# Where SyncE issues the ten DMAs that copy the video table: one between every two table slices, or all behind the last slice

## The chip, the cores and the metric

The kernel runs on one core of one Trainium2 chip. The metric is the device time of one launch in microseconds; the number shown is the median of three runs. The core has five engines with an instruction queue each: TensorE (PE, with its weight loads as PEld), VectorE (DVE), ScalarE (ACT), GpSimd (POOL) and SyncE (SP), which only issues DMAs here. All DMAs, whoever issues them, run on the core's 16 DMA engines. Memory of the device is called DRAM below, the on-chip buffer SBUF, and the accumulator of TensorE PSUM.

## What is computed

A recommender scores 512 requests, each with a history of 200 videos. Sizes: tables of V = 12500 rows of E = 64 floats (6 for the user, 8 for the item, 4 for the context), hidden sizes 256 and 128 of the attention net, 1664 features, deep layers of 512, 256 and 256.

```
hist_emb = item_emb[0][hist_ids]                       # 512 x 200 x 64: the video table
attn_in  = concat([q, hist_emb, q - hist_emb, q * hist_emb])
score    = mlp3(attn_in, A1, a1, A2, a2, A3, a3)       # per history entry
w        = softmax(where(mask, score, -1e9)) * mask; w = w / sum(w)
hist_att    = (w * hist_emb).sum(1)
author_pool = mean_pool(item_emb[1][hist_author_ids], mask)
tag_pool    = mean_pool(item_emb[7][hist_tag_ids], mask)
base  = concat([18 categorical embeddings, 3 small dense nets,
                hist_att, author_pool, tag_pool, tv * hist_att, tv - hist_att])
xl    = three cross layers over base
deep  = mlp3(base, D1, d1, D2, d2, D3, d3)
y     = concat([xl, deep]) @ Wh + bh
```

## The kernel before

The 512 requests are paired (request s with s + 256) and worked off in 16 **blocks** of 16 pairs. Block 0 is written out; the other blocks run in loops. In a block TensorE takes eight steps, p = 0 to 7, of two pairs each: first layer (L522), one-hot products that count author and tag ids (L534), second layer (L559), third layer (L568).

**The video table and its gathers.** The history rows of a block come by indirect DMA, issued by GpSimd at L410: 25 chunks (c = 0 to 24) of 128 history entries, twice each (one for either request of a pair), so 50 gathers of 128 rows of 256 bytes per block, 800 in all. TensorE turns them by transposes (L510, group g is chunks 4g to 4g + 3) and ScalarE writes them to `embT` (L807). The buffer `emb` holds one block: the gathers of group g of block b + 1 wait (`emb_t`) until group g of block b has been turned. In block 0, groups 0 and 1 are turned ahead of the steps, group 2 in step 1, 3 in step 2, 4 in step 4, and so on to 6. The gathers of blocks 0 and 1 read the input `item_emb[0]`. Those from block 2 on read `spare`, a copy of that table in a DRAM tensor of the kernel's own, and GpSimd waits for it (`pool.wait_ge(copied, 16 * (NCOPY + 2))`) between its last gather of block 1 and its first of block 2. After block 15 GpSimd issues a load of part of D1 (L438) and 68 gathers of the categorical rows.

**The copy.** SyncE issues it: `copy_rest` is two small DMAs (L337, L338: the last 212 rows and 128 repeats of the last row), `copy_rows(n)` is one of eight DMAs of 1536 rows, 384 KB (L332), from DRAM to DRAM. I call the eight copy 0 to copy 7. All ten count up `copied`.

**The table slices.** The author table (`item_emb[1]`) and the tag table (`item_emb[7]`) are brought into SBUF in block 0, in 14 **slices** of 448 KB, 0 to 13, seven for each table (L355; the last slice of either table has a second, small DMA at L359). There are three slots for them, in the half of `embT` that block 0 doesn't use. Each slice is split into three bf16 parts in `parts`: ScalarE rounds it (`first_part`, L784, which waits for the slice), VectorE subtracts (`residual`, L1038), ScalarE rounds again (`second_part`, L789), VectorE subtracts again (`third_part`, L1044). Slice n can be issued when `third_part(n - 3)` is done, since it takes its slot; slices 6 and 13 wait for a memset behind it (`tab_zero`). These pieces stand among the work of block 0: in step p, ScalarE has `first_part(2p + 3)` and `first_part(2p + 4)` between a ReLU of the first layer and the ReLU of the second (L832), so an unlanded slice holds up L832 and with it TensorE's next L559.

**SyncE's queue** in block 0 is slices 0 to 8; the two DMAs that move the first four rows of scores (`Sc<-srow`, L374, waits for ScalarE's L843 in step 2); slices 9 to 12; the scores of step 4; slice 13; the rest of the scores. ScalarE's next write to `srow` waits for the move before it. The lines that set the order:

```
for n in range(n0, n1):                      # load_slices(n0, n1)
    if COPY0 < n <= COPY0 + NCOPY:
        copy_rows(n - COPY0 - 1)
    if n == COPY0:
        copy_rest()
```

with COPY0 = 3 and NCOPY = 8: `copy_rest` stands ahead of slice 3, copy 0 ahead of slice 4, and so on to copy 7 ahead of slice 11.

Of the kernel before, what the change touches and what calls it, by code (L numbers as in the profile page):

```python
# [36 lines left out]
def recommender(nc, user_cat, user_num, ctx_cat, ctx_num, hist_ids, author_ids, tag_ids, hist_mask,  # L37
# [44 lines left out]
    with ExitStack() as ctx:  # L82
# [207 lines left out]
        SOFT = 15  # L290
        NCOPY = 8
        CROWS = V // (NCOPY * P) * P
        COPY0 = 3


        KNUM, KATT, KPOOL, KMIX = F_NUM // P, F_ATT // P, F_POOL // P, F_MUL // P
# [5 lines left out]
        @block.sync  # L302
        def _(sp):
            sp.dma_start(hid_i.rearrange("c (g p) -> c g p", p=P),
                         hist_ids.rearrange("b l -> (b l)").rearrange("(g c p) -> c g p", c=GR, p=P)
                         ).then_inc(ld_hid, 16)
            for t, off in ((user_cat, 0), (item_cat, NU), (ctx_cat, NU + NI)):
                sp.dma_start(cat_i[:, :, off:off + t.shape[1]],
                             t.rearrange("(q p) f -> p q f", p=P)).then_inc(ld_cat, 16)

            for h in range(2):
                sp.dma_start(A1d[E * h:E * h + E, :, :], A1.rearrange("(f e) n -> e f n", e=E)).then_inc(ld_w, 16)
            sp.dma_start(A2s[:, :, :], A2.rearrange("(k p) m -> p k m", p=P)).then_inc(ld_w, 16)
            for t, src in enumerate((author_ids, tag_ids)):
                sp.dma_start(ids_i[t].rearrange("p (q l) -> p q l", l=L),
                             src.rearrange("(q p) l -> p q l", p=P)).then_inc(ld_ids, 16)
            sp.dma_start(msk_i.rearrange("p (q l) -> p q l", l=L),
                         hist_mask.rearrange("(q p) l -> p q l", p=P)).then_inc(ld_ids, 16)
            def load_mask(b):
                for h in range(2):  # L320
                    r0 = HALF * h + PB * b
                    sp.dma_start(mrow[PB * h:PB * h + PB, :],
                                 hist_mask[r0:r0 + PB, :] if isinstance(b, int) else hist_mask[bass.ds(r0, PB), :]
                                 ).then_inc(ld_mrow, 16)

            load_mask(0)

            sp.wait_ge(ld_vec, 16 * N_VEC)
            sp.wait_ge(ld_ids, 48)
            def copy_rows(n):  # L330
                r = slice(CROWS * n, CROWS * (n + 1))
                sp.dma_start(spare[r, :].rearrange("(p b) e -> p (b e)", p=P),  # L332
                             item_emb[0, r, :].rearrange("(p b) e -> p (b e)", p=P)).then_inc(copied, 16)

            def copy_rest():
                r = slice(CROWS * NCOPY, V)
                sp.dma_start(spare[r, :], item_emb[0, r, :]).then_inc(copied, 16)  # L337
                sp.dma_start(spare[V:V + P, :], item_emb[0, V - 1:V, :].to_broadcast([P, E])).then_inc(copied, 16)  # L338

            def load_slices(n0, n1):  # L340
                for n in range(n0, n1):
                    if COPY0 < n <= COPY0 + NCOPY:
                        copy_rows(n - COPY0 - 1)
                    if n == COPY0:
                        copy_rest()
                    dst = slot[n % 3]
                    g0 = SG * (n % NSL)
                    rows = item_emb[(1, NI - 1)[n // NSL], 2 * P * g0:min(2 * P * (g0 + SG), V), :]
                    full = rows.shape[0] // (2 * P)
                    rest = rows.shape[0] - 2 * P * full  # L350
                    if rest:
                        sp.wait_ge(tab_zero, n // NSL + 1)
                    elif n >= 3:
                        sp.wait_ge(tab_sub, half2(n - 3))
                    sp.dma_start(dst[:, 0:2 * full, :].rearrange("p (g b) e -> p g (b e)", b=2),  # L355
                                 rows[0:2 * P * full, :].rearrange("(g p b) e -> p g (b e)", p=P, b=2)
                                 ).then_inc(ld_tab[n], 16)
                    if rest:
                        sp.dma_start(dst[0:rest // 2, 2 * full:2 * full + 2, :].rearrange("p b e -> p (b e)"),  # L359
                                     rows[2 * P * full:, :].rearrange("(p b) e -> p (b e)", b=2)  # L360
                                     ).then_inc(ld_tab[n], 16)


            SLICES = (9, 13, NS2)
            load_slices(0, SLICES[0])

            def move_scores(b, first):
                if not first:
                    sp.wait_ge(soft, SOFT * (b - 1) + 7)
                    load_mask(b)  # L370
                for n in range(4):
                    sp.wait_ge(srow_ok, 4 * b + n + 1)
                    for h in range(2):
                        sp.dma_start(Sc[PB * h + 4 * n:PB * h + 4 * n + 4, :],  # L374
                                     srow[0:97:32, L * h:L * h + L]).then_inc(sc_moved[n], 16)
                    if first and n < 2:
                        load_slices(SLICES[n], SLICES[n + 1])

            move_scores(0, True)
            with sp.Fori(1, NBLK) as b:  # L380
                move_scores(b, False)


            sp.wait_ge(pl_ok, 2 * Q)
            sp.dma_start(D1l, D1[P * KE:, :].rearrange("(k p) n -> p k n", p=P)).then_inc(ld_late, 16)
            sp.dma_start(D2s, D2.rearrange("(k p) n -> p k n", p=P)).then_inc(ld_late, 16)
            sp.dma_start(D3s, D3.rearrange("(k p) n -> p k n", p=P)).then_inc(ld_late, 16)
            sp.dma_start(wh2, Wh[FEAT:, :].rearrange("(a n) o -> a (n o)", a=1).to_broadcast([P, H3])).then_inc(ld_late, 16)
            sp.wait_ge(finT_ok, 1)
            sp.dma_start(out.rearrange("(q p) -> q p", p=P), finT).then_inc(out_ok, 16)  # L390
            sp.wait_ge(out_ok, 16)
# [924 lines left out]
```

## Time and profile before

| | |
|---|---|
| median of 3 runs | 1175.31 us (1174.6 to 1176.07) |
| the profiled execution: its time, its span | 1180.25 us, 1178.4 us |
| TensorE busy | 1048.2 us, 89% of the span |
| GpSimd busy | 846.1 us, 72% |
| ScalarE busy | 755.8 us, 64% |
| VectorE busy | 621.0 us, 53% |

Times in the rows are microseconds from the start of the span. "Busy" of GpSimd at L410 is the time in which it writes one gather's descriptors; the gather itself runs on the DMA engines afterwards. "Landing" is the time from the issue of a DMA until it has finished. The DMA share is the mean busy share of the 16 DMA engines.

### The profile page before, as it was taken

Reading aid. Unit: us, or ns where it says so; the run is one execution under the profiler, and the core shown is the slowest. Engines: PE = TensorE matmul, PEld = TensorE weight load, DVE = VectorE, ACT = ScalarE, POOL = GpSimd, SP = SyncE. Lnnn points to the kernel's source line nnn. Section 1 sums busy time; section 2 is a strip of 40 time slices with the busy share of each in tenths; the row PEclk is TensorE's granted clock in tenths of the full one; section 3 lists DMA queues with packets and bytes.
Section 4 is the critical chain, followed back from the end, with each engine's and each line's share of the span. In section 5 each row is a group of like instructions: output and inputs, shape, how many; then the busy total and the mean of one; then the engine's idle time right before and its main releaser. Section 6 shows DMA issues by size and latency. Waiting matters only on the chain.

```text
span 1178.4 us, 24486 instructions
## 1 busy us (share of the span) xinstructions
PE 1048.2 (89%) x7362; PEld 706.0 (60%) x7362; DVE 621.0 (53%) x1749; ACT 755.8 (64%) x1812; POOL 846.1 (72%) x883
## 2 busy tenths in 40 slices
PE   2433379999999999999999999999999999999898
PEld 1322146676667666766676667666766667666543
DVE  6442255646574656464646564656565655665311
ACT  2544278757775877576767776778667776786111
POOL 6777247777777777777777777777777777777770
PEclk9966579999999999999999999999999999999999
DMA  8989842111111111111111111111111111115640
GB/s 143 52 80 79 72 92 27 29 29 29 31 29 29 29 30 29 28 30 30 30 28 28 30 29 29 28 31 29 28 30 29 29 27 30 28 29 72 128 27 3
DMA packets 52459, 47.71 MB, mean 40 GB/s; under 512 B 19233, under 2 KB 36866, under 8 KB 52178
## 3 DMA queue, kind: packets, MB, share of 16 engines
q0 software_dynamic: 28240, 29.94, 21.5%
q1 hardware_dynamic: 21994, 15.81, 4.7%
q8 instruction: 75, 1.23, 0.5%
q14 instruction: 78, 0.64, 0.2%
q10 hardware_dynamic: 2072, 0.10, 0.1%
HBM read 45.37 MB, written 3.23 MB: 41 GB/s over the span
## 4 chain that ended last, share of the span: by engine, by line
PE 63%; POOL 18%; issue 7%; DMA 7%; ACT 3%; DVE 2%; SPq 1%; POOLq 0%; ACTq 0%; DVEq 0%
PE ps L559 23%; POOL emb L410 14%; PE ps L522 12%; PE ps L534 11%; DMA embT<-in_L_rec_item_emb 5%; PE ps L544 4%; PE ps L568 4%; PE ps L510 3%; PE ps L687 3%; POOL parts L410 3%; PE ps L582 2%; DMA emb<-in_L_rec_item_emb,istage 1%; ACT idT L796 1%; DMA parts<-in_L_rec_item_emb,cat_x 1%; PE ps L738 1%
## 5 line engine op out<-in xcount | busy, mean ns | idle before, releaser
L410 POOL DMA_INDIRECT emb<-spare,istage x700 | 661.8, 945 | 213.3 <-issue 209.7
L559 PE MATMUL ps<-h,A2s 128*128 128x400 f32 x1024 | 412.5, 526 | 57.5 <-ACT h L832 56.3
L815 ACT ACTIVATE h<-ps,qbias 128x200 f32<-128x200 f32 x1024 | 353.7, 433 | 90.5 <-PE ps L522 89.0
L1069 DVE TENSOR_TENSOR oh_lo<-ps,idT 100x1024 bf16<-100x1024 bf16 x242 | 166.8, 689 | 207.3 <-PE ps L534 206.8
L559 PEld LDWEIGHTS ps<-h,A2s 128*128 128x128 f32 x1024 | 180.8, 197 | 157.3 <-ACT h L832 58.8
L522 PE MATMUL ps<-embT,wq 64*128 64x200 f32 x2048 | 216.4, 347 | 17.4 <-issue 12.0
L534 PEld LDWEIGHTS ps<-oh_hi,oh_lo 100*128 100x128 bf16 x2048 | 180.4, 130 | 79.5 <-issue 65.7
L534 PE MATMUL ps<-oh_hi,oh_lo 100*128 100x98 bf16 x2048 | 217.3, 285 | 1.9 <-ACT cnt L825 1.8
L832 ACT ACTIVATE h<-ps,vecT 128x400 f32<-128x400 f32 x256 | 153.4, 599 | 84.3 <-PE ps L559 84.1
L522 PEld LDWEIGHTS ps<-embT,wq 64*128 64x128 f32 x2048 | 173.3, 189 | 56.0 <-issue 34.4
L825 ACT ACTIVATE cnt<-ps 128x392 bf16<-128x392 f32 x256 | 129.3, 505 | 60.9 <-PE ps L534 53.0
L410 POOL DMA_INDIRECT emb<-in_L_rec_item_emb,istage x100 | 110.3, 1103 | 63.2 <-PE ps L510 33.6
L1060 DVE SCALAR_TENSOR_TENSOR wq<-A1p,qT,ps 128x256 f32<-128x256 f32 x242 | 109.7, 477 | 49.2 <-PE ps L522 44.6
L1069 DVE TENSOR_TENSOR oh_hi<-ps,idT 100x784 bf16<-100x784 bf16 x242 | 134.2, 555 | 0.0
L1123 DVE CUSTOM_DVE_ANT_0 junk<-ps,embT 128x200 bf16<-128x200 f32 x256 | 83.1, 362 | 73.1 <-PE ps L582 73.1
L510 PE MATMUL ps<-ident,emb 128*128 128x128 f32 x400 | 69.7, 290 | 11.4 <-DMA emb<-in_L_rec_item_emb,istage 11.4
L510 PEld LDWEIGHTS ps<-ident,emb 128*128 128x128 f32 x400 | 46.6, 150 | 54.2 <-issue 39.2
L807 ACT ACTIVATE embT<-ps 128x512 f32<-128x512 f32 (+1 forms) x112 | 61.5, 549 | 8.8 <-PE ps L510 8.7
L544 PEld LDWEIGHTS ps<-parts,cnt 128*128 128x128 bf16 x784 | 64.9, 98 | 3.1 <-ACT cnt L825 2.6
L544 PE MATMUL ps<-parts,cnt 128*128 128x192 bf16 x784 | 66.0, 246 | 0.0
L843 ACT ACTIVATE srow<-ps,a3c 128x400 f32<-128x400 f32 x64 | 38.1, 595 | 32.0 <-PE ps L568 32.0
L568 PE MATMUL ps<-h,A3s 128*32 128x400 f32 x512 | 56.5, 513 | 0.5
(155 smaller groups left out, 548.0 us busy)
## 6 DMA issues: line engine op xcount, KB each, us to landing
emb<-spare,istage POOLq DMA_INDIRECT x700, 2.4
embT<-in_L_rec_item_emb SPq DMA_DIRECT2D x12, 448.0 KB, 10.4
spare<-in_L_rec_item_emb SPq DMA_DIRECT2D x8, 384.0 KB, 17.5
Sc<-srow SPq DMA_DIRECT2D x128, 3.1 KB
parts<-in_L_rec_D SPq DMA_DIRECT2D x1, 2048.0 KB, 11.2
emb<-in_L_rec_item_emb,istage POOLq DMA_INDIRECT x100, 14.0
parts<-in_L_rec_D POOLq DMA_DIRECT2D x1, 1280.0 KB, 6.9
embT<-in_L_rec_item_emb SPq DMA_DIRECT2D x2, 384.0 KB
```

Source lines behind the costliest of these rows:

```text
L410: pool.indirect_dma_start(out=dst, out_offset=None, in_=table, in_offset=bass.IndirectOffsetOnAxis(ap=idx, axis=0)).then_inc(done, 16)
L510: i = nc.tensor.transpose(ps[:, BTR, P * n:P * n + P], emb[:, c, :], ident[:, :])
L522: i = mm(ps[:, BZ1 + 2 * (j % 2) + h, L * m:L * m + L], wq[E * h:E * h + E, j % 2, P * m:P * m + P], embT[E * h:E * h + E, u, L * j:L * j ...
L534: i = mm(ps[:, BCN, v:VS * NHI:VS], oh_lo[0:LH, j % 2, 2 * v + h, :], oh_hi[0:LH, j % 2, 2 * v + h, :], start=(h == 0), stop=(h == 1))
L544: i = mm(ps[:, bank, 0:3 * E], cnt[:, hi, :], parts[t][:, hi, :], start=(hi == 0), stop=(hi == NHI - 1))
L559: i = mm(z2, A2s[:, c, :], h1[:, j % 2, c, :], start=(c == 0), stop=(c == HK - 1))
L568: i = mm(ps[32 * n:32 * n + 32, BSC, 0:2 * L], A3s[:, :], h2[:, n, :], start=True, stop=True, tile_position=(0, 32 * n))
L815: i = nc.scalar.activation(h1[:, j % 2, m, L * h:L * h + L], ps[:, BZ1 + 2 * (j % 2) + h, L * m:L * m + L], ACT.Relu, bias=bias)
L825: nc.scalar.activation(cnt[:, :, v0:v0 + VS], ps[:, BCN, 0:VS * NHI].rearrange("p (h v) -> p h v", v=VS), ACT.Copy).then_inc(cn_mv, 1)
L832: nc.scalar.activation(h2[:, j % 4, :], ps[:, BZ2, 0:2 * L], ACT.Relu, bias=vecT[:, R_A2:R_A2 + 1]).then_inc(h2_ok, 1)
L1060: v.scalar_tensor_tensor(out=wq[:, j % 2, :], in0=A1p[:, :], scalar=q, in1=kA1 if const else A1hd[:, :], op0=ALU.mult, op1=ALU.add).then_i ...
L1069: i = v.tensor_tensor(oh[0:LH, j % 2, :, :].rearrange("l v (m d) -> l v m d", d=2), (kiota if const else iota)[0:LH, comp, 0:n].rearrange( ...
```

## The change

Nothing is added or removed. The ten copying DMAs leave `load_slices`, and all ten are issued in one piece behind slice 13, in the branch of `move_scores(0, True)` that follows the scores of step 4. The constant COPY0 goes. GpSimd's wait for `copied` stands where it stood.

```
--- before.py
+++ after.py
@@ -290,7 +290,6 @@
         SOFT = 15
         NCOPY = 8
         CROWS = V // (NCOPY * P) * P
-        COPY0 = 3
@@ -339,10 +338,6 @@
             def load_slices(n0, n1):
                 for n in range(n0, n1):
-                    if COPY0 < n <= COPY0 + NCOPY:
-                        copy_rows(n - COPY0 - 1)
-                    if n == COPY0:
-                        copy_rest()
                     dst = slot[n % 3]
@@ -375,6 +370,10 @@
                     if first and n < 2:
                         load_slices(SLICES[n], SLICES[n + 1])
+                    if first and n == 1:
+                        copy_rest()
+                        for r in range(NCOPY):
+                            copy_rows(r)
```

SyncE's queue from slice 0 on, before (L355 and L359 are slices, L337, L338 and L332 the copy):

```order
L355 DMA embT<-in_L_rec_item_emb 128x7x128 x3
L337 DMA spare<-in_L_rec_item_emb 16x848
L338 DMA spare<-in_L_rec_item_emb 128x64
L355 DMA embT<-in_L_rec_item_emb 128x7x128
L332 DMA spare<-in_L_rec_item_emb 16x6144
```

From there a slice and a copy follow each other in turn. SyncE's queue from slice 0 on, now (line numbers of the changed file: L350 and L354 are slices, L369 the scores):

```order
L350 DMA embT<-in_L_rec_item_emb 128x7x128 x6
L350 DMA embT<-in_L_rec_item_emb 128x6x128
L354 DMA embT<-in_L_rec_item_emb 106x128
L350 DMA embT<-in_L_rec_item_emb 128x7x128 x2
L369 DMA Sc<-srow 4x200 x2
L350 DMA embT<-in_L_rec_item_emb 128x7x128 x4
```

No copy is left between slices 0 and 12. The end of block 0's part of SyncE's queue, before:

```order
L355 DMA embT<-in_L_rec_item_emb 128x7x128 x2
L374 DMA Sc<-srow 4x200 x2
L355 DMA embT<-in_L_rec_item_emb 128x6x128
L359 DMA embT<-in_L_rec_item_emb 106x128
L374 DMA Sc<-srow 4x200 x4
```

and the same place now, with L336, L337 and L331 as the copy:

```order
L369 DMA Sc<-srow 4x200 x2
L350 DMA embT<-in_L_rec_item_emb 128x6x128
L354 DMA embT<-in_L_rec_item_emb 106x128
L336 DMA spare<-in_L_rec_item_emb 16x848
L337 DMA spare<-in_L_rec_item_emb 128x64
L331 DMA spare<-in_L_rec_item_emb 16x6144 x8
L369 DMA Sc<-srow 4x200 x4
```

Ten DMAs have come between slice 13 and the last two moves of block 0's scores. The queues of the other engines hold the same instructions in the same order as before.

## Rows read from the trace of the kernel before

**Rows 1.** Chain of waits near the end, then TensorE in order of time.

```profile
1109.23 7.19 DMA parts<-in_L_rec_item_emb,cat_x
1116.55 1.09 PE L676 MATMUL ps<-ident,parts 128*128 128x128 f32 x4 [5.00 <-DMA parts<-in_L_rec_item_emb,cat_x]
```

**Rows 2.** GpSimd in order of time: start, duration, operation, idle before and its end.

```profile
126.71 0.94 POOL L410 DMA_INDIRECT emb<-in_L_rec_item_emb,istage  x1 [0.30 <-issue]
159.93 0.94 POOL L410 DMA_INDIRECT emb<-in_L_rec_item_emb,istage  x1 [32.27 <-PE ps L510]
172.89 2.68 POOL L410 DMA_INDIRECT emb<-in_L_rec_item_emb,istage  x1 [1.04 <-PE ps L510]
189.35 0.94 POOL L410 DMA_INDIRECT emb<-spare,istage  x1 [0.30 <-issue]
```

**Rows 3.** Waits of GpSimd from 190 to 1100 us: total, times, longest.

```profile
POOL emb L410 <- PE ps L510: 3.7, 12, 0.3
```

**Rows 4.** Waits from 0 to 300 us: total, times, longest.

```profile
ACT parts L784 <- DMA embT<-in_L_rec_item_emb: 50.8, 6, 18.2
```

**Rows 5.** Chain of waits in block 0, its DMA pieces: start, duration.

```profile
36.10 11.75 DMA emb<-in_L_rec_item_emb,istage
...
58.02 13.37 DMA embT<-in_L_rec_item_emb
...
86.33 16.08 DMA embT<-in_L_rec_item_emb
...
161.74 3.95 DMA embT<-in_L_rec_item_emb
```

**Rows 6.** ScalarE in order of time: `first_part` of slices 7, 8 and 9.

```profile
116.42 0.95 ACT L784 ACTIVATE parts<-embT 128x896 bf16<-128x896 f32 x1 [0.46 <-DMA embT<-in_L_rec_item_emb]
...
137.69 0.95 ACT L784 ACTIVATE parts<-embT 128x896 bf16<-128x896 f32 x1 [18.21 <-DMA embT<-in_L_rec_item_emb]
...
148.68 0.95 ACT L784 ACTIVATE parts<-embT 128x896 bf16<-128x896 f32 x1 [3.79 <-DMA embT<-in_L_rec_item_emb]
```

**Rows 7.** SyncE in order of time: the issues of slices 8 and 13.

```profile
117.11 0.37 SPq L355 DMA_DIRECT2D embT<-in_L_rec_item_emb  x1
...
165.08 0.37 SPq L355 DMA_DIRECT2D embT<-in_L_rec_item_emb  x1
```

**Rows 8.** Copies 1, 4, 5 and 7, each alone: issue in ns, start, landing.

```profile
L332 SPq DMA_DIRECT2D spare<-in_L_rec_item_emb x1: 572/572/572, 58.4 to 58.4; - x1
DMA to landing us min/median/max: 13.9/13.9/13.9
...
L332 SPq DMA_DIRECT2D spare<-in_L_rec_item_emb x1: 5342/5342/5342, 94.7 to 94.7; - x1
DMA to landing us min/median/max: 24.0/24.0/24.0
...
L332 SPq DMA_DIRECT2D spare<-in_L_rec_item_emb x1: 3497/3497/3497, 124.6 to 124.6; - x1
DMA to landing us min/median/max: 21.5/21.5/21.5
...
L332 SPq DMA_DIRECT2D spare<-in_L_rec_item_emb x1: 572/572/572, 147.2 to 147.2; - x1
DMA to landing us min/median/max: 4.9/4.9/4.9
```

**Rows 9.** The gathers issued from 100 to 120 us and their landing.

```profile
L410 POOL DMA_INDIRECT emb<-in_L_rec_item_emb,istage x16: 940/944/1328, 99.4 to 118.8; - x16
DMA to landing us min/median/max: 16.5/19.0/20.5
```

**Rows 10.** Stretches: last three columns are TensorE's granted clock, DMA share, GB/s.

```profile
30.00:40.00 10.00, 3.71 (x13) 2.34 (x13) 3.46 (x8) 9.69 (x10) 7.56 (x9) 1.00 0.89 25
176.00:190.00 14.00, 13.47 (x95) 8.79 (x95) 8.95 (x16) 12.22 (x30) 11.26 (x10) 1.00 0.30 23
200.00:230.00 30.00, 29.89 (x215) 20.07 (x214) 20.18 (x59) 24.24 (x63) 22.68 (x25) 1.00 0.15 29
```

## The prediction

> **What bounds the kernel now.** I began at the end of the chain of waits and then asked which engine never rests. The chain ends on GpSimd's stream of gathers, one DMA and then TensorE, and TensorE had stood idle for 5.0 us before it took that DMA's data [rows 1]. So the last thing to be late is a gather, not the matrix work. GpSimd in order of time shows where that stream is anchored: it issues gathers back to back until 127.7 us, stands 32.3 us for TensorE's transposes of group 4, which block 0 makes in its step 4, restarts at 159.93, waits 1.04 us more for group 5, and takes its first gather from `spare` at 189.35 [rows 2]. From there to 1100 us the waits table has 12 waits of 0.3 us at most, which is no more than the gap between any two gathers [rows 3]. The kernel before is therefore one rigid stream from 172.89 us on. Whatever moves the restart of GpSimd moves the end by the same amount, if TensorE moves too; whatever makes GpSimd wait for `copied` at 189.35 delays the end one for one, for there is no slack behind it. That wait costs nothing now.
>
> What holds the restart back is block 0, and block 0 is held back by slices: ScalarE's `first_part` stood 50.8 us in 6 waits for slices [rows 4]. The chain has slice 4 (13.4 us from issue to landing), slice 6 (16.1) and later slice 12 (3.95) in it [rows 5]; slice 8 was waited for 18.2 us and slice 9 for 3.8 [rows 6]. TensorE and GpSimd hang on the same steps, so both move together.
>
> **Part one: the copies leave the slices' way.** What does a copy cost a slice? Two readings. The first counts only what stands ahead in SyncE's own queue. Slice 4 was issued at 58.02 and landed at 71.4 [rows 5]; copy 1 was issued right behind it at 58.4 and landed at 72.3 [rows 8], so a copy takes 0.9 us behind a slice. Copy 4 landed at 118.7 [rows 8], 2.3 us behind slice 7 (116.4) [rows 6] and 1.6 us after slice 8 had been issued [rows 7]. Copy 5 landed at 146.1 [rows 8], 8.4 us behind slice 8 (137.7) [rows 6], and stood ahead of slice 9. Now slices 4 and 6 had no copy ahead of them that had not landed, so by this reading they gain nothing; slice 8 gains 1.6 us and slice 9 its whole wait of 3.8 us, for it could then be taken 7.2 us after slice 8 at the earliest. Sum: 1.6 + 3.8 = 5.4 us. This is the lower end.
>
> The second reading takes the 16 DMA engines as one server that works off all that was issued before. Its evidence: slices that found SyncE's queue empty took ever longer, 13.4 us at 58, 16.1 at 86, 20.6 at 117 (137.69 less 117.11) [rows 5 to 7], and the gathers grew alike, from 11.8 us at 36 to a median of 19.0 at 100 to 120 [rows 5, 9]. A slice lands when the gathers issued before it land. Every copy that was pushed in made that backlog longer. A copy is 0.9 us of work, the two small DMAs of `copy_rest` I estimate at 0.4 together (85 KB against 384 KB gives 0.2, and they are the less efficient shapes). Then, from step to step, with the DMA engines about 0.9 busy, so that a slice issued d earlier also has 0.9 d less of gathers before it:
>
> - the last transposes ahead of step 0 wait for a gather [rows 5]: 0.4 us earlier;
> - slice 4: 0.4 + 0.9 of copy work gone, and 0.4 for the earlier issue: 1.7 us earlier;
> - slice 6: 0.4 + 3 x 0.9 = 3.1 gone, and 0.9 x 1.7 = 1.5: 4.6 earlier;
> - slice 8: 0.4 + 5 x 0.9 = 4.9 gone, and 0.9 x 4.6 = 4.1: 9.0 earlier;
> - slice 9: the wait of 3.8 us goes: 12.8 earlier.
>
> Slices 10 to 13 were issued when the gathers had drained, and the one of them on the chain takes 3.95 us [rows 5]: nothing more to win. So part one is worth 5.4 to 12.8 us. I take 11, near the upper end, because the growth of both landing times together is what the second reading asks for and the first doesn't explain.
>
> Here the Trainium skill speaks for the lower end. Its page "DMA: Bandwidth & Descriptors", section "Queues, rings and completion order", says that a DMA engine takes turns between the queue rows that have work, packet by packet. By that rule a long backlog in GpSimd's row would not hold up a slice in SyncE's, and the sum would be 5.4 instead of 12.8. The trace speaks against it, with slices at 13.4, 16.1 and 20.6 us beside an ever longer backlog [rows 5 to 7].
>
> **Part two: the copies behind slice 13.** Slice 13 is issued at 165.08 [rows 7], and GpSimd comes to its wait for `copied` at 189.35 [rows 2], 24.3 us later. Both hang on the same steps of block 0, so this distance stays when both move 11 us ahead: 154 and 178. In it must fit slice 13 itself (4.0 us, like slice 12 [rows 5]), the two small copies (about 1) and eight copies. At 0.9 each this is 4 + 1 + 7.2 = 12.2 us; at copy 4's 2.3 it is 23.4, still inside; at copy 5's 8.4 it is 72. The break-even is (24.3 - 5) / 8 = 2.4 us a copy. I take 1 to 1.5, since gathers at that time use 0.30 of the DMA engines [rows 10] and copy 7, issued with other transfers ahead of it just after the gathers had drained, was home in 4.9 us in all [rows 8]. So GpSimd's wait stays free, with some 7 to 11 us to spare. The 18 gathers that run beside the copies are for groups 4 to 6 of block 1, which TensorE turns half a block later or more: their lateness is covered.
>
> **The other queue that is passed.** On SyncE the ten issues now stand ahead of the moves of scores of steps 6 and 7. An issue cost 0.57 us when the queue was free and up to 5.3 when a slice was still being fed in [rows 8]. Nine at 0.6 and one at 4 make about 10 us, from 154 to 164. The scores of step 6 come behind the transposes of step 5, which freed the gather of 172.89 [rows 2], so not before 162 now; their move lands behind the copies, at 170 at the latest. ScalarE needs it only for the next write to `srow`, two steps on. I cost it at nothing; the cover is those two steps, and the price beyond is one for one in block 1's first steps.
>
> **Sum.** -11.0 + 0 + 0 = -11 us. The profiled execution's span of 1178.4 us becomes 1167.4; the same shift on the median of the runs, 1175.31 us, which lies 3 us below that span, gives 1164.3 us.
>
> **The rivals.**
>
> *Only SyncE's own queue counts* (the first reading): -5.4 us, about 1170 us. For it: copy 1 cost only 0.9 us. Against it: the growing landing times.
>
> *GpSimd comes to wait for the copy.* If eight copies in a row beside gathers cost more than 2.4 us each, the surplus is paid in full, eightfold: at 3 us each 4 + 1 + 24 - 24.3 = 4.7 us of wait, total 1169; the gain is used up at (24.3 + 11 - 5) / 8 = 3.8 us a copy; at 5 us each it is 20.7 of wait and 1185. For it: one of the four copies in the rows took 8.4. Against it: that one was in the backlog of gathers, which is gone by then.
>
> *The gathers stay dear until the table has been copied; this ends slower.* Gathers from `item_emb[0]` alone filled 0.89 of the DMA engines at 30 to 40 us, but 0.30 at 176 to 190, at the same pace and from the same table; those from `spare` fill 0.15 [rows 10]. Between the two stands the copy, which reads the whole table, and a pause of GpSimd. If it was the copy, then in the changed kernel the gathers after the restart, at 149 us, are still the dear ones. Slice 12, issued at 150.7, takes 13.4 us as slice 4 did, not 3.95: it lands at 164.1, 1.6 us before the time of now (165.7) and not 11. Slice 13 follows another 13.4 later at 177.5, which holds up step 6 and so the last gathers of block 1 by some 4 us against now. Eight copies at 2.3 behind it (18.4, and 1) end at 197. GpSimd goes on at 197 instead of 189.35: 7.7 us slower, 1183 us. It decides as soon as the copies end after 189.35. Against it: a pause that drains a backlog explains the cheap gathers just as well.
>
> *Without the copies no backlog forms at all*: slices land in 4 us, and nearly all of the 50.8 us goes. GpSimd can restart no earlier than it has issued what it may, 32.3 us before now [rows 2]: 1143 us. Against it: at 30 to 40 us no slice and no copy was under way and the share was 0.89.
>
> That the change doesn't do what it says is no case here: the order of SyncE's queue shows it.
>
> **Chances.** Forecast 0.43 (its own range 1160 to 1168); only SyncE's queue 0.17; GpSimd waits for the copy 0.14, a third of it still faster, a third level, a third slower; dear gathers 0.16; no backlog 0.06; none of these 0.04. What a measurement of this kernel can tell from no change is about 0.2%, 2.4 us: faster 0.43 + 0.17 + 0.06 + 0.05 + 0.01 = 0.72, same 0.06, slower 0.16 + 0.05 + 0.01 = 0.22. The range goes from 1157 to 1183: it leaves out the case without backlog, the worst of the waits for the copy and half of the dear gathers.
>
> **What would show it.** Right: ScalarE's waits for slices fall from 50.8 to about 40; slices 6 and 8 land in some 13 and 16 us; the first gather from `spare` starts at about 178 with 0.3 us of idle before it; all copies land before that. The rule of turns: slices 4 and 6 as slow as before. Copy late: a new wait of GpSimd on a DMA into `spare`. Dear gathers: DMA share of 0.9 behind the restart and slices 12 and 13 at 13 us. What would make the prediction wrong at once is the first gather from `spare` starting later than 189.35.

## The result, and the profile after

The changed kernel takes 1149.0 us (median of 4 runs, 1148.0 to 1151.5) beside 1175.7 us of the kernel before on the same chip: ratio 0.978, 95% interval 0.976 to 0.979, 26.7 us faster. The forecast was 1164.3 us in a range of 1157 to 1183. The direction was right; the size was more than twice the forecast, and the time lies below the range.

The profiled execution has a span of 1147.0 us. That of the kernel before took 1180.25 us, while the kernel's other runs on record took 1169.4 to 1176.8: a few us of what its rows show are that execution's own. Waits of the changed kernel from 0 to 300 us (total, times, longest), beside [rows 4]:

```profile
ACT parts L783 <- DMA embT<-in_L_rec_item_emb: 16.5, 5, 6.2
```

The waits for slices fell from 50.8 to 16.5 us. The chain of waits in block 0, its DMA pieces (start, duration), beside [rows 5]:

```profile
36.52 7.61 DMA emb<-in_L_rec_item_emb,istage
...
53.74 6.17 DMA embT<-in_L_rec_item_emb
...
74.69 4.61 DMA embT<-in_L_rec_item_emb
...
94.17 5.86 DMA embT<-in_L_rec_item_emb
...
108.87 3.77 DMA embT<-in_L_rec_item_emb
...
122.71 3.98 DMA embT<-in_L_rec_item_emb
```

These are a gather and then slices 4, 6, 8, 10 and 12. Slice 4 now takes 6.2 us for 13.4, slice 6 4.6 for 16.1 (both from the issue of its second, small DMA), slice 8 5.9 for 20.6. The gathers issued from 100 to 120 us, beside [rows 9]:

```profile
L409 POOL DMA_INDIRECT emb<-in_L_rec_item_emb,istage x14: 940/944/2774, 99.6 to 119.3; - x14
DMA to landing us min/median/max: 3.9/4.7/6.1
```

They land in 4.7 us where they took 19.0, and there are 14 of them in that time, not 16. GpSimd in order of time, beside [rows 2] (start, duration, operation, idle before and its end):

```profile
107.48 2.17 POOL L409 DMA_INDIRECT emb<-in_L_rec_item_emb,istage  x1 [0.30 <-issue]
109.96 2.77 POOL L409 DMA_INDIRECT emb<-in_L_rec_item_emb,istage  x1 [0.30 <-issue]
...
162.79 0.94 POOL L409 DMA_INDIRECT emb<-spare,istage  x1 [0.30 <-issue]
```

GpSimd doesn't pause at all any more. Its pause of 32.3 us is gone, and its first gather from `spare` starts at 162.79 instead of 189.35, 26.6 us earlier. Behind that its stream runs as before, with no wait above 0.3 us from 190 to 1100 us, beside [rows 3]:

```profile
POOL emb L409 <- PE ps L509: 2.4, 8, 0.3
```

In all traces with a copy, of the two kernels and of the runs below, 984.2 to 989.6 us pass from the first gather from `spare` to the end, so the end moves with that gather to within some 5 us. The two profiled spans differ by 31.4 us (1178.4 and 1147.0): 26.6 of them in this shift, the rest behind it (989.1 and 984.2 us from that gather to the end). That the shift equals the gain of the medians, 26.7 us, to a tenth is chance.

The shift is not 32.3, because some gathers now take 2.2 to 2.8 us to issue. They overlap VectorE's two subtractions of a slice, and these now come sooner and so fall among the first 100 gathers more often: 8 of these take over 1.9 us to issue, where 4 did.

```profile
107.75 1.08 DVE L1043 TENSOR_TENSOR parts<-embT,parts 128x896 bf16<-128x896 f32 x1
109.83 1.08 DVE L1037 TENSOR_TENSOR embT<-embT,parts 128x896 f32<-128x896 f32 x1
110.84 1.08 DVE L1043 TENSOR_TENSOR parts<-embT,parts 128x896 bf16<-128x896 f32 x1
```

The Trainium skill has this in "SBUF — State Buffer", section "SBUF: two separate sides": VectorE and GpSimd share a pair of SBUF ports that one of them holds for a whole instruction, and a VectorE operation with two inputs in SBUF shuts out a GpSimd operation that reads SBUF. The subtractions have two such inputs, and a gather reads its indices from `istage`. The rows agree: the two gathers take 2.17 and 2.77 us where an issue otherwise takes 0.94, and both end 0.8 us after the end of a subtraction (109.65 after 108.83, 112.73 after 111.92).

The copies, in time: from 126.9 on SyncE issues all ten; the last two of the large ones (issue in ns, then landing):

```profile
L331 SPq DMA_DIRECT2D spare<-in_L_rec_item_emb x2: 733/2076/3420, 134.5 to 135.3; - x2
DMA to landing us min/median/max: 15.0/16.0/17.1
```

The last one landed at 135.3 + 17.1 = 152.4 us, 10.4 us before GpSimd comes to its wait. What the copies leave behind stays, however. Stretches of the changed kernel (last three columns: TensorE's clock, DMA share, GB/s), beside [rows 10]:

```profile
30.00:40.00 10.00, 3.91 (x14) 2.39 (x14) 3.44 (x7) 8.73 (x9) 7.59 (x8) 1.00 0.89 26
...
154.00:162.00 8.00, 8.00 (x58) 5.29 (x51) 3.99 (x8) 6.52 (x16) 6.12 (x7) 1.00 0.91 27
176.00:190.00 14.00, 13.90 (x97) 9.41 (x97) 8.52 (x24) 10.36 (x26) 10.61 (x12) 0.97 0.13 27
```

From 154 to 162 us, with the copy complete, hardly anything but gathers runs, the DMA engines count as 0.91 busy at 27 GB/s, and a gather takes 13.2 us to land; from 176 us on, with only gathers from `spare` left, the share is 0.13. A move of scores was caught in that backlog: chain of waits,

```profile
155.96 13.09 DMA Sc<-srow
```

and VectorE waited 4.8 us for it in block 1. GpSimd's stream, which doesn't wait for it, sets the end, so this costs nothing at the end.

### The profile page after: what moved, and what is told of

Its sections match the earlier page's. It is cut to its first block, busy times and chain, and to the rows that moved or that the text cites. A ratio compares the mean times of both kernels' runs of the same rounds, so it can differ in the third digit from the quotient of the medians.

```text
span 1147.0 us, 24486 instructions
## 1 busy us (share of the span) xinstructions
PE 1050.0 (92%) x7362; PEld 707.2 (62%) x7362; DVE 620.8 (54%) x1749; ACT 755.4 (66%) x1812; POOL 852.3 (74%) x883
## 4 chain that ended last, share of the span: by engine, by line
PE 80%; POOL 6%; DMA 5%; issue 4%; ACT 3%; DVE 2%; SPq 0%; ACTq 0%; DVEq 0%; POOLq 0%
PE ps L558 30%; PE ps L521 16%; PE ps L533 14%; PE ps L543 5%; PE ps L567 4%; PE ps L509 4%; POOL emb L409 3%; PE ps L686 3%; POOL parts L409 3%; PE ps L581 2%; DMA embT<-in_L_rec_item_emb 2%; DMA Sc<-srow 1%; DMA emb<-in_L_rec_item_emb,istage 1%; ACT idT L795 1%; PE ps L737 1%
## 5 line engine op out<-in xcount | busy, mean ns | idle before, releaser
L521 PE MATMUL ps<-embT,wq 64*128 64x200 f32 x2048 | 216.7, 348 | 14.0 <-issue 11.7
L409 POOL DMA_INDIRECT emb<-in_L_rec_item_emb,istage x100 | 116.4, 1164 | 30.5 <-issue 30.2
L509 PEld LDWEIGHTS ps<-ident,emb 128*128 128x128 f32 x400 | 46.6, 150 | 51.2 <-issue 36.7
## 6 DMA issues: line engine op xcount, KB each, us to landing
parts<-in_L_rec_D SPq DMA_DIRECT2D x1, 2048.0 KB, 12.2
```

The costliest lines, as they stand in the source:

```text
L409: pool.indirect_dma_start(out=dst, out_offset=None, in_=table, in_offset=bass.IndirectOffsetOnAxis(ap=idx, axis=0)).then_inc(done, 16)
L509: i = nc.tensor.transpose(ps[:, BTR, P * n:P * n + P], emb[:, c, :], ident[:, :])
L521: i = mm(ps[:, BZ1 + 2 * (j % 2) + h, L * m:L * m + L], wq[E * h:E * h + E, j % 2, P * m:P * m + P], embT[E * h:E * h + E, u, L * j:L * j ...
```

## What the gathers read

The rows raise a question: why do 32 KB gathers at 25 GB/s fill the engines, when those from `spare` don't? The inputs hold the answer, and I had passed over it. Of the history ids, 77% are 12499 or more, and the index is capped to the table. In blocks 0 and 1 the cap is V - 1 in every partition, so about 98 of a gather's 128 rows are one and the same row of DRAM. From block 2 on the cap is V - 1 + partition: that is what the 128 repeats at the end of `spare` are for. The 77% follow from the ranges from which the inputs are drawn. This gives theory A: a gather that reads one row some hundred times is served in about the 1.25 us in which the next one is issued, so a backlog, once made, doesn't drain, and slices and copies land behind it. Its rival, theory B: a copy next to a slice holds up that slice, whatever the gathers read.

## The experiments

**One row or many.** The kernel before, copies between the slices, with the ids spread (cut where ... stands):

```
+            pool.iota(cap_j[:, :], pattern=[[0, 1]], base=V - P, channel_multiplier=1).then_inc(cap_ok, 1)
...
+            v.tensor_copy(capl[:, :], cap_j[:, :]).then_inc(capl_ok, 1)
...
             for b in range(2):
-                v.tensor_scalar(istage[:, b, :, :], hidx[:, :, CH * b:CH * b + CH], float(V - 1), None, ALU.min).then_inc(staged, 1)
+                v.tensor_scalar(istage[:, b, :, :], hidx[:, :, CH * b:CH * b + CH], capl[:, 0:1], None, ALU.min).then_inc(staged, 1)
```

> The kernel before, with one change: in blocks 0 and 1 the ids outside the table are capped to rows 12372 + partition (128 different rows), not all to row 12499. So the first 100 gathers fetch other rows for those ids, and their part of the output is not the reference's; the number and size of all DMAs stay. Theory A (some three quarters of the ids are outside the table and are capped to one row of the input; gathers that read one DRAM row some 100 times each are served no faster than they are issued, a backlog stands, and slices and copies land behind it): with the rows spread the gathers land in 3 to 4 us, slices in 4 to 6 us although the copies stand between them, ScalarE's waits for slices fall from 50.8 to under 16 us, and the kernel takes 1145 to 1152 us. Theory B (a copy next to a slice holds that slice up, whatever the gathers read): slices stay at 13 to 20 us and the time at 1170 to 1176 us.

Measured: 1151.0 us, ratio to before 0.980 (0.977 to 0.982). Waits from 0 to 300 us, gathers issued from 100 to 120 us, and the stretch from 30 to 40 us:

```profile
ACT parts L788 <- DMA embT<-in_L_rec_item_emb: 11.5, 5, 3.8
...
L414 POOL DMA_INDIRECT emb<-in_L_rec_item_emb,istage x12: 940/1059/3184, 98.5 to 119.4; - x12
DMA to landing us min/median/max: 2.3/3.2/6.1
...
30.00:40.00 10.00, 4.63 (x18) 3.17 (x20) 3.42 (x8) 9.57 (x11) 7.56 (x9) 1.00 0.09 24
```

The same DMAs, the same bytes, the same order of SyncE's queue as before, and nearly the whole gain is there. The DMA share at 30 to 40 us falls from 0.89 to 0.09 at nearly the same GB/s (25 and 24). Theory B falls: the copies between the slices cost next to nothing where the gathers are cheap. One of the two DMAs of `copy_rest` still reads its one row 128 times here, at 20.7 us, and the gathers of 26 to 40 us land in 2.4 us all the same.

**The changed kernel with the ids spread** (the same edit on it).

> The changed kernel with the ids outside the table spread over 128 rows in blocks 0 and 1 (their part of the output is not the reference's). It asks what is left to win. Theory A with GpSimd's own stream as the floor: slices land in 4 us and the waits for slices fall from 16.5 to about 11 us, but GpSimd never paused in the changed kernel either, so the time stays within 1146 to 1151 us. If block 0's slices were still the bound, it would be 1141 to 1145 us.

Measured: 1148.6 us, ratio to before 0.979 (0.977 to 0.982), level with the changed kernel. Waits for slices are 11.7 us, and the first gather from `spare` starts at 161.9. Theory A's floor holds: cheaper gathers don't shorten GpSimd's stream, and the time stays.

**Slower issue of the gathers.** The kernel before, with

```
                     for h in range(2):
+                        if isinstance(b, int):
+                            pool.wait_ge(pad_ok, 50 * b + 2 * c + h)
+                            pool.memset(pad[:, :], 0.0).then_inc(pad_ok, 1)
                         gather(emb[:, c, E * h:E * h + E], table, istage[:, u, h, c:c + 1], got[c])
```

> The kernel before, with a memset of 128x256 floats on GpSimd ahead of each of the 100 gathers of blocks 0 and 1, which slows their issue from 1.25 us to some 1.5 us apiece. It adds work to an engine that then pauses 32 us. Theory A (the backlog exists because gathers are issued as fast as they are served): slower issue drains the backlog, slices land in 5 to 10 us, and the kernel gets faster, 1150 to 1168 us, although GpSimd has more to do. Theory B: slices as slow as before, and the same time or slower, 1175 to 1190 us.

Measured: 1162.7 us, ratio 0.991 (0.989 to 0.994): 0.9% faster, with more work on the engine that sets the end. GpSimd in order of time, and waits from 0 to 300 us:

```profile
63.76 0.95 POOL L412 DMA_INDIRECT emb<-in_L_rec_item_emb,istage  x1 [0.16 <-issue]
64.71 0.33 POOL L432 MEMSET pad<- 128x256 f32 x1
65.20 0.94 POOL L412 DMA_INDIRECT emb<-in_L_rec_item_emb,istage  x1 [0.16 <-issue]
...
ACT parts L789 <- DMA embT<-in_L_rec_item_emb: 13.8, 5, 3.8
```

A gather every 1.44 us instead of 1.25, and the backlog is gone although all copies stand between the slices. A memset of 160 columns sets the pace nearer:

> The kernel before with a memset of 128x160 floats ahead of each of the first 100 gathers, which should set their pace at about 1.33 us; 1.25 without it, 1.44 in before_pace. Theory A: a gather of blocks 0 and 1 is served in about 1.2 us, so even this small slack drains part of the backlog that the copies make: waits for slices of 15 to 35 us, where before has 50.8 and before_pace 13.8, and since GpSimd loses only some 8 us to the memsets, 1150 to 1166 us. If the pace were beside the point, 1172 to 1182 us.

Measured: 1158.1 us, ratio 0.987 (0.985 to 0.990), 15.4 us of waits for slices. A gather comes every 1.36 us, not 1.33. The small slack drains nearly as much, and GpSimd loses less: its first gather from `spare` starts at 171.9 us, and at 175.5 with the larger memset. Block 0 waits no longer for slices in either run than in the changed kernel (16.5 us), yet their spans are 9.5 and 13.0 us longer than its own, about as much as their first gathers from `spare` are later (9.1 and 12.7). So it is GpSimd's stream, and not block 0, that sets the end there.

**Where the copy stands beside the slice.** The kernel before, with the copy behind the wait for the slot and directly ahead of its slice. This also makes every copying DMA later by that wait: `copy_rest` is issued at 41.3 us instead of 16.5, copy 0 at 54.3 instead of 41.2.

```
-                    if COPY0 < n <= COPY0 + NCOPY:
-                        copy_rows(n - COPY0 - 1)
-                    if n == COPY0:
-                        copy_rest()
                     ...
                         sp.wait_ge(tab_sub, half2(n - 3))
+                    if COPY0 < n <= COPY0 + NCOPY:
+                        copy_rows(n - COPY0 - 1)
+                    if n == COPY0:
+                        copy_rest()
```

> The kernel before, with each copying DMA issued behind the wait for the slice's slot and directly ahead of the slice, not ahead of that wait. So no copy is issued right behind a slice, and the same bytes are moved in the same steps. Theory A: the backlog is the same, slices land as late as before or 1 us later each; 1172 to 1185 us. Theory B, in the form that a copy issued right behind a slice slows that slice: slices 4, 6 and 8 land in 6 to 8 us and the time falls to about 1155 us.

Measured: 1172.3 us, ratio 0.9995 (0.997 to 1.002): no change, as theory A has it, and not theory B's 6 to 8 us for slices 4, 6 and 8. Its chain of waits has slices 4, 6 and 8 at 11.4, 16.2 and 18.8 us:

```profile
54.81 11.43 DMA embT<-in_L_rec_item_emb
...
82.26 16.16 DMA embT<-in_L_rec_item_emb
...
113.76 18.80 DMA embT<-in_L_rec_item_emb
```

But the backlog is not the same, as the expectation had it. With `copy_rest` later, the gathers of 26 to 40 us land in 7.7 us where the kernel before has 10.3, and those from 80 to 130 us in 12 to 13 where it has 16 to 19. So two things changed in this run, and slices 6 and 8, with their copies directly ahead, are later than the gathers of their time. That a copy directly ahead costs its slice something by itself beside dear gathers stays possible.

**Which of the copies.** First, the changed kernel with `copy_rest` alone back ahead of slice 3:

```
                 for n in range(n0, n1):
+                    if n == 3:
+                        copy_rest()
...
                     if first and n == 1:
-                        copy_rest()
```

> The changed kernel, with only the two small copying DMAs (the last 212 rows, and 128 repeats of the last row) put back ahead of slice 3; the eight large ones stay behind slice 13. Theory A: the DMA that reads the one last row 128 times is another gather of the dear kind and pushes the early gathers' landing up by 1 to 4 us; slices 3 and 4 a few us later, 1150 to 1156 us. Theory B: 85 KB is no copy to speak of, 1149 us as in the changed kernel.

Measured: 1154.6 us, ratio to before 0.984 (0.982 to 0.987). Gathers issued from 26 to 40 us land in 9.3 us, 7.1 in the changed kernel, and the waits for slices rise from 16.5 to 19.4. These two DMAs move 85 KB and delay others by some 2 us; one of them reads the one row 128 times, but which of the two does it was not tried. The trace is of an execution of 1149.0 us, no slower than the changed kernel. The other three took 1153.5 to 1156.5, and no trace shows where.

Second, the mirror image, the kernel before with `copy_rest` alone behind slice 13:

> The kernel before, with only the two small copying DMAs moved behind slice 13; the eight large ones stay between the slices. Theory A: the early gathers land in 7 us as in the changed kernel, not in 11; from there each copy adds about 1.1 us of backlog, and the slower steps leave less time in which it drains: slices 8 and 10 at 10 to 17 us, 1158 to 1172 us. If the two small DMAs were the whole cause, 1149 to 1152 us; if they were none of it, 1175 us.

Measured: 1165.7 us, ratio 0.995 (0.992 to 0.997). The waits for slices are 34.8 us, the gathers of 26 to 40 us land in 6.2. The trace is of the fastest of eight executions (1160.9 to 1170.8). By the medians the eight large copies alone make more than half of the loss.

Third, the changed kernel with copies 0 and 1 back ahead of slices 4 and 5 (`if n == 4 or n == 5: copy_rows(n - 4)`):

> The changed kernel with copy 0 and copy 1 put back ahead of slices 4 and 5; copy_rest and copies 2 to 7 stay behind slice 13. Theory A: two times 0.9 us of work in the backlog at 41 and 54 us, so slice 4 lands in 7 to 8 us where it took 6.2 and the gathers of 60 to 80 us in 6 to 7 where they took 4.9; it drains by 100 us, and GpSimd, which has some us of pause to lose before it is late, hides most of it: 1149 to 1153 us. If a copy behind a slice costs that slice 7 us by itself, slices 3 and 4 take 13 us and the time is 1158 us or more.

Measured: 1150.3 us, ratio 0.980 (0.978 to 0.982); 21.6 us of waits for slices, slice 4 in 7.1 us, gathers of 60 to 80 us in 7.1. Two copies cost some 1 to 2 us of landing, and GpSimd's stream hides nearly all of it. That slice 8 still took 7.2 us at 100 us shows again how slowly such a backlog drains.

Fourth, all ten between slices, but later (`COPY0 = 5`):

> The kernel before with COPY0 = 5: the two small copying DMAs ahead of slice 5 and copies 0 to 7 ahead of slices 6 to 13, so all ten are still issued between slices, but after the first 60 us, when in the changed kernel the backlog had drained from 8 to 5 us. Theory A: a copy in every step adds 1.1 us, VectorE's faster steps slow the issue of gathers by about as much, and the backlog stays short: 1148 to 1158 us, near the changed kernel. If a copy next to a slice were what costs, the time would be near that of the kernel before, 1165 to 1175 us.

Measured: 1164.4 us, ratio 0.993 (0.991 to 0.995). This was a miss: I had expected 1148 to 1158. Slices 6, 8 and 10 took 9.8, 12.2 and 17.8 us. What I make of it, without a run of its own: a copy in every step is more than the gathers leave room for, and each slower step delays VectorE's subtractions, which had held back GpSimd: 22 gathers were issued from 95 to 125 us here, 24 in the kernel before, 19 in the changed one.

**Without any copy.** The changed kernel without the ten DMAs and the wait, all gathers from `item_emb[0]`, all ids capped to row 12499:

```
-                    if first and n == 1:
-                        copy_rest()
-                        for r in range(NCOPY):
-                            copy_rows(r)
...
-            pool.iota(cap_i[:, :], pattern=[[0, 1]], base=V - 1, channel_multiplier=1).then_inc(cap_ok, 1)
+            pool.iota(cap_i[:, :], pattern=[[0, 1]], base=V - 1, channel_multiplier=0).then_inc(cap_ok, 1)
...
-            pool.wait_ge(copied, 16 * (NCOPY + 2))
...
-                gather_block(b, 0, False, spare)
-                gather_block(b + 1, 1, False, spare)
+                gather_block(b, 0, False, item_emb[0])
+                gather_block(b + 1, 1, False, item_emb[0])
```

> The changed kernel without the copy: the ten copying DMAs and GpSimd's wait for them are gone, all 800 history gathers read item_emb[0], and ids outside the table are capped to row 12499 in every block. The result is the reference's. Theory A: now all blocks' gathers are of the dear kind; the DMA share stays at 0.8 to 0.95 from block 2 on where it was 0.15, and gathers land in 5 to 20 us instead of 2.4. If one is served in at most the 1.25 us in which the next is issued, a block's lead in the buffer covers that, and only the last gathers come later: 1150 to 1165 us. If it takes more than 1.25 us the lateness adds up over 700 gathers and the time goes over 1200 us.

Measured: 1208.0 us, ratio 1.031 (1.027 to 1.035). The gathers issued from 150 to 162 us, those from 300 to 500, and the stretch from 200 to 300 us:

```profile
L405 POOL DMA_INDIRECT emb<-in_L_rec_item_emb,istage x11: 941/947/948, 149.5 to 162.0; - x11
DMA to landing us min/median/max: 3.6/3.7/3.9
...
L405 POOL DMA_INDIRECT emb<-in_L_rec_item_emb,istage x155: 942/947/996, 299.8 to 499.2; - x155
DMA to landing us min/median/max: 7.7/11.8/15.6
...
200.00:300.00 100.00, 90.20 (x672) 63.04 (x672) 49.98 (x141) 64.36 (x162) 75.60 (x81) 0.97 0.89 28
```

The landing grows with no copy and no slice on its way, from 3.7 us at 150 to 11.8 at 320 to 400 us, and falls where GpSimd pauses (23 waits, 35.0 us in all, for TensorE's transposes; 5.6 us for the gathers of 600 to 700). So a gather of this kind is served a little slower than one in 1.25 us: 8.1 us over some 170 gathers is 0.05 us each, which makes about 1.3, an estimate that takes in the small transfers beside them. This fits the two runs with the memset, where a gather every 1.36 us drained the backlog. It also means that such a backlog makes itself, slowly.

Neither branch of the expectation held as it stood. The time is over 1200 us, but the lateness didn't add up over 700 gathers: it stayed under 16 us. What costs is something that I had not thought of. TensorE and ScalarE stand without any engine or named DMA to wait for, in stretches of up to 13.6 us; waits from 190 to 1060 us, and one of them on TensorE:

```profile
PE ps L516 <- issue: 34.5, 6, 9.0
ACT h L826 <- issue: 22.8, 4, 11.9
ACT h L809 <- issue: 18.6, 5, 13.6
...
944.46 3.21 PE L516 MATMUL ps<-embT,wq 64*128 64x200 f32 x16 [7.60 <-issue]
```

In the changed kernel the longest of that kind is 2.7 us on TensorE. The page of the profile lists two DMA queues for instructions, and an instruction fetch that lands behind such a backlog would look like this. That is not shown: the queues have the same 75 and 78 packets with and without the dear gathers.

**Without any copy, ids spread**:

> The changed kernel without the copy, as in no_copy, but with the ids outside the table spread over the last 128 rows of item_emb[0] in every block (those ids' part of the output is not the reference's). Theory A: what makes a gather from the input dear is the one row alone, not the table or where it lies, so item_emb[0] is then as good as spare: DMA share about 0.13, gathers land in 2.4 us in all blocks, 1146 to 1151 us. If the input tensor itself were slow to gather from, the time would stay near the 1208 us of no_copy.

Measured: 1148.8 us, ratio 0.979 (0.977 to 0.980); DMA share 0.12 from 200 to 300 us, landing 2.4 us. The input table is as good to gather from as `spare`. The 59 us between this run and the last are the price of the one row. The first DMA queue, which holds the gathers, has the same packets in both, here no_copy and then this run (packets, MB, their time as a share of the 16 engines' span):

```profile
q0 software_dynamic: 28240, 29.94, 71.4%
...
q0 software_dynamic: 28240, 29.94, 13.1%
```

The mean packet of that queue takes over five times as long with the one row.

## Why the prediction was wrong

**Right.** The bound: the end hangs on GpSimd's stream, its restart on block 0, block 0 on the slices. Of the two readings the second, that a slice lands behind the gathers issued before it, was the nearer one: in the changed kernel slices take 4 to 6 us where gathers take 4 to 7, and with cheap gathers (before_spread) the copies between the slices cost next to nothing. One piece of its evidence was not what it was taken for: slice 8 did not find SyncE's queue empty, since copy 4 landed 1.6 us after its issue. The lower end of 5.4 us fell. That the DMA engines take turns between queues is not refuted by it, for turns with packets that take over five times as long, as no_copy shows them, would hold up a slice too. What fell is the inference that a backlog of gathers in another queue doesn't hold up a slice.

**The step that failed** is the list from step to step in part one. It had slice 4 landing 1.7 us earlier, slice 6 4.6 and slice 8 9.0. They landed 11.5, 23.1 and 37.7 us earlier (slice 4 at 59.9 for 71.4, slice 8 at 100.0 for 137.7). From issue to landing alone slice 4 gained 7.2 us and slice 8 14.7. So block 0 stopped holding GpSimd at all, and the gain of part one ended only at GpSimd's own stream, at 26.6 us and not 11. What was off in it:
1. `copy_rest` was put at 0.4 us by its bytes. With it at 16 us, the gathers of 26 to 40 us land in 9.3 and 10.3 us (rest_early and the kernel before). In the changed kernel and the four runs that issue it after 40 us (copy_ahead, rest_late, two_early, copy_from6) they land in 6.2 to 7.7. That is 2 to 4 us.
2. The drain. I took the DMA engines as 0.9 busy, from the share, and let 0.9 us of gathers go for each us that a slice is issued earlier. A share of 0.89 doesn't tell how late the gathers are: it stands at 30 to 40 us in both kernels, at a landing of some 12 us and of under 8. It does fall once the backlog is gone: 0.30 at 176 to 190 us [rows 10], where the gathers that started from 171 to 189 us landed in 4.4 us. The gathers were served almost at the pace of their issue, so what decides is how many come. In the changed kernel the faster steps bring VectorE's subtractions forward, these stretch GpSimd's issues, and 19 gathers come from 95 to 125 us instead of 24. That loop, faster steps, fewer gathers, shorter backlog, faster slices, was in no term. The two runs with the memset show how strongly a slower issue acts; how much of the gain the loop makes was not measured by itself.
3. The terms don't add. Slice 4 took 8.7 us with `copy_rest` alone ahead of it, 5.6 with copy 0 alone, 6.2 with neither and 13.4 with both. Each is one execution, and the last is the slow one of the kernel before. How much of its 7.2 us is the change's stays open.

**Part two** held in its outcome and not in its numbers, and that was luck. GpSimd never waited for the copies, but the last seven took 17.0 us together to land, 2.4 each, exactly my break-even. The last landed 26.4 us after slice 13's issue, and the distance in which all had to fit was put at 24.3: at that distance GpSimd would have waited 2.1 us. The distance had grown to 36.7, because GpSimd no longer hung on block 0's steps: slice 13 was issued 39.0 us earlier, the first gather from `spare` only 26.6.

**The moves of scores**, costed at nothing, landed as late as 13.1 us after their issue and held up VectorE for 4.8 us. This costs nothing at the end, since GpSimd sets it, and not by the cover that I named.

**The rivals.** The nearest to the truth was the one with the chance of 0.06, no backlog: 1143 us, with GpSimd's pause as the cap. It should have been 1149: the cap of 32.3 us needs GpSimd to issue at 1.25 us throughout. My argument against it was the DMA share of 0.89 without slice or copy, which doesn't tell a landing of 12 us from one of under 8. The slower rival, dear gathers until the table has been copied, rested on the right question and the wrong answer. They are dear for the row that they read, before and after the copy: at 154 to 162 us, with the copy complete, the share is 0.91. The 0.30 that the rival rested on was the pause, as its counter-argument said: behind it the same gathers landed in 4.4 us.

## What to carry to other kernels

Before a trace is read for why gathers are slow, look at the indices: many ids that are clamped to one row make a gather dear (1208.0 us for this kernel with all 800 of them so), and spreading them over 128 rows removes it (1148.8 us). Where a stream is served about as fast as it is issued, a queue drains slowly or not at all, so a small extra transfer can delay many later ones until the stream pauses or slows; take the landing times, not the share of busy DMA engines, as the measure. And when an engine's pause is the cap of a gain, price the cap with the pace that the engine will have when its neighbours are faster.

## What was unexpected

A memset on the engine that sets the end made the kernel 16 us faster (1158.1 for 1173.7, the runs beside it). A DMA share of 0.89 at 25 GB/s became 0.09 at 24 with only the row numbers changed. Two DMAs of 85 KB together, issued 25 us later, let the early gathers land 2.6 us sooner (copy_ahead). And with 800 dear gathers ScalarE loses up to 13.6 us and TensorE up to 9.0 at a time without anything named to wait for; what they wait for stays open.
